# A two-layer gated attention stack: setup rebuilt, and every f32 product of the batches issued whole

## The chip, the cores and the metric

The kernel runs on one core of one Trainium2 chip. The metric is the time of one execution on the device in microseconds (us), the median of several runs. A core has five engines that work side by side and wait for each other by semaphores: TensorE (PE: matrix products; PEld: its weight loads), VectorE (DVE), ScalarE (ACT), GpSimd (POOL) and SyncE (SP, which issues most of the transfers). Products end in PSUM, eight banks of 128 x 512 f32; GpSimd can't reach them.

## The reference

Four batches of 256 tokens with 128 features pass two layers. Each layer adds a gated cross-attention to a context of 512 x 96 and then a gated feed-forward part, both on layer-normed rows:

```python
x = x + tanh(g_xattn[0]) * attention(layernorm(x), ctx, Wq, bq, Wk, bk, Wv, bv)       # "a": one head of 128
x = x + tanh(g_ffn[0])   * fp4_ffn(layernorm(x), w_gate, w_up, w_down)                # "b": 352 hidden, 4-bit grid
x = x + tanh(g_xattn[1]) * attention16(layernorm(x), ctx, ..., W1, b1, W2, b2)        # "c": 16 heads of 8, then an MLP
x = x + tanh(g_ffn[1])   * experts(layernorm(x), Wr, W1, b1, W2, b2)                  # "d": top 1 of 8 experts
```

In "a" the query is (LN(x) Wq + bq) / sqrt(128), the key ctx Wk + bk, the value ctx Wv + bv. In "b" weights and rows are rounded in blocks of 16 to eight magnitudes before each product. All products are f32 in result; the scores of "c" are made of bf16 parts.

## The kernel before, in words

**Order.** Every engine runs one long program, and the order of its steps is written out as a table, PLACES (line 57): a step such as `s0` (scores of the first 128 rows of "a") has one place for each of the four batches. `walk(s)` goes through all steps by place, and each engine issues its share of a step when it comes to it. So the table sets, on every engine, what stands behind what. Between engines only semaphores hold: `Steps` counts one for each group of steps.

**The parts of a batch.** Rows are handled in two halves of 128 (t = 0, 1).

- "a": `ctxT` turns the context (a row of ones is appended for the biases), `k0` makes the keys, `v0` the values, `aT` turns the normed rows, `q0` makes the queries; for each half `s` scores, `pT` turns the probabilities, `pv` multiplies by the values. VectorE takes the maximum (`mx`) and writes the residual `x1`. All of it passes through one bank, psD, so half 1's scores wait for half 0's residual.
- "b": `xq_*` quantizes the rows, `gate`, `up` and `down` are products, `hq_*` quantizes the hidden rows, five VectorE steps and two GpSimd products for each half. All of it passes through one bank, psG: gate, then up once VectorE has read gate, then the next half.
- "c": `k1`, `q1`, `v1`; keys and queries are split into three bf16 parts by ScalarE and GpSimd (`k1_rest`, `k1_mid`, `k1_last`, the same for q1), stored to DRAM (`k1_store`, `q1_store` on SP) and loaded back stacked by head (`load0` to `load3`). `s{g}_{i}` are 32 score products a batch for the maxima, each read by VectorE; `e{g}_{i}` 32 for the exponentials, read by ScalarE; `values{g}` multiply.
- The tail: `oT`, `outT`, `w1`, `w2`, then routing; after the last batch come 15 expert tiles.

The scores of "c" are the long middle. Around them the table weaves "a" and "b" of the later batches and the tails of the earlier ones.

**Products.** `mm4` (line 601) issues an f32 product as four products of 32 output columns each, which land in the four 32-partition quarters of the bank. All f32 products of "a", "b", `k1`, `v0`, `v1`, `q1`, `w1` and `w2` use it. Each instruction leaves two records in the trace. The expert products and all transposes are issued whole (`mm`, line 598).

**Setup.** VectorE clears `pay`, sets rows of ones, clears `v_live`, and ahead of batch 0's layer norm clears the stacks `qs` and `ks` (lines 1618 to 1631). SP loads the first layer's weights, then the quantization weights, then the rest. VectorE quantizes the weights in ten steps: `w_scale` (three), `w_norm`, `w_magic`, `w_add`, `w_sub`, `w_out`; `w_turn` turns them. GpSimd makes the identity and other constants.

Of the kernel before, what the change touches and what calls it, by code (L numbers as in the profile page):

```python
# [58 lines left out]
        (1, 27, 75, 144, "ctxT"), (2, 30, 80, 152, "k0"), (5, 34, 76, 141, "a_stat"), (3, 31, 81, 153, "a_ln"),  # L59
# [7 lines left out]
        (33, 79, 150, 272, "b_stat"), (28, 86, 170, 283, "b_ln"), (37, 92, 168, 292, "xq_amax"),  # L67
        (38, 93, 176, 297, "xq_inv"), (39, 94, 185, 302, "xq_exp"), (40, 95, 189, 306, "xq_magic"),
        (43, 96, 194, 309, "xq_add"), (44, 97, 197, 315, "xq_sub"), (42, 90, 202, 329, "xqT"),
# [7 lines left out]
        (84, 165, 300, 434, "c_stat"), (87, 180, 308, 442, "c_ln"), (88, 184, 316, 454, "cT"),  # L77
# [34 lines left out]
        (390, 499, 619, 656, "dT"), (398, 526, 626, 657, "logit"), (399, 527, 627, 658, "equal"),  # L112
        (408, 528, 628, 659, "prefer"), (422, 529, 644, 660, "first"), (423, 530, 645, 661, "choose"),
        (439, 557, 646, 662, "route"), (440, 558, 647, 663, "gate"), (441, 559, 648, 665, "rank"),
        (504, 562, 641, 667, "dest"),],
}


# [1836 lines left out]
```

## Time and profile before

| | |
|---|---|
| median of 3 runs | 294.0 us (293.79 to 294.99) |
| the profiled execution | 294.97 us, span of its instructions 293.2 us |
| busy | PE 244.3 us (83%), PEld 136.8, DVE 198.3 (68%), ACT 159.8 (55%), POOL 98.9 (34%) |
| chain that ended last | PE 65%, DVE 17%, ACT 8%, issue 5%, POOL 3% |
| its largest lines | PE L599 on psC 12%, psA 11%, psB 11%; PE L604 on psG, psX, psD 6% each; DVE L1500 4% |
| transfers | 31.39 MB, mean 107 GB/s |

The span is the time from the first to the last instruction; the execution's own time has 1.77 us around it. A busy TensorE in these tables is one with a product somewhere in its pipeline, not one at its peak. The chain is followed back from the last instruction, at each step to what released it. L604 is the line inside `mm4`, L599 that inside `mm`.

### The profile page before, as it was taken

To read this page: it belongs to the slowest core of one execution; us is meant where nothing else is said; L and a number is where in the kernel's file an instruction comes from. 1 tells how busy PE (TensorE), PEld (TensorE's weight loads), DVE (VectorE), ACT (ScalarE), POOL (GpSimd) and SP (SyncE) were. 2 spreads that over 40 slices of the span, in tenths; PEclk is the share of its full clock that TensorE was granted. 3 is DMA by queue.
4 is the path that set the end of the run, shared out by engine and by line. 5 is a ranking of instruction groups with operands and counts; after the bars stand their busy time and mean duration, and the time that the engine had idled before them with its cause. 6 is when DMAs were issued, how large, how long until landed. Compare 5 with 4: busy or idle time off the path is not lost.

```text
span 293.2 us, 7314 instructions
## 1 busy us (share of the span) xinstructions
PE 244.3 (83%) x2676; PEld 136.8 (47%) x2676; DVE 198.3 (68%) x521; ACT 159.8 (55%) x375; POOL 98.9 (34%) x224
## 2 busy tenths in 40 slices
PE   2147876666958999999999989999998989889993
PEld 1033541442324454545535655544544444379892
DVE  6854154863699999998989998789964115435542
ACT  2024465344423976676857878567867724046641
POOL 4030161553133632242616237012503021205554
PEclk9999999995799999999999999999999999999998
DMA  4575042365862069341031062312400010486640
GB/s 112 140 185 150 0 136 92 111 205 190 261 136 94 23 213 310 67 134 44 0 99 42 3 145 89 112 31 75 109 4 1 2 36 2 138 269 178 203 127 12
DMA packets 30112, 31.39 MB, mean 107 GB/s; under 512 B 5428, under 2 KB 25067, under 8 KB 30077
## 3 DMA queue, kind: packets, MB, share of 16 engines
q1 hardware_dynamic: 19693, 19.43, 24.5%
q10 hardware_dynamic: 9520, 9.90, 10.3%
q0 software_dynamic: 864, 1.59, 1.6%
q8 instruction: 22, 0.36, 0.5%
q14 instruction: 13, 0.11, 0.1%
HBM read 15.80 MB, written 15.42 MB: 106 GB/s over the span
## 4 chain that ended last, share of the span: by engine, by line
PE 65%; DVE 17%; ACT 8%; issue 5%; POOL 3%; POOLq 0%; ACTq 0%; DVEq 0%
PE psC L599 12%; PE psA L599 11%; PE psB L599 11%; PE psG L599 7%; PE psG L604 6%; PE psX L604 6%; PE psD L604 6%; DVE nmx L1500 4%; ACT pT L1177 2%; PE psX L854 2%; DVE ks L1629 1%; POOL rstd L1724 1%; PE psD L610 1%; POOL q_norm L1744 1%; DVE q_exp L1315 1%
## 5 line engine op out<-in xcount | busy, mean ns | idle before, releaser
L1500 DVE TENSOR_REDUCE nmx<-psB 128x1 f32<-128x512 f32 x128 | 82.0, 683 | 9.9 <-PE psB L599 9.3
L1177 ACT ACTIVATE pT<-psA 128x512 f32<-128x512 f32 x128 | 70.2, 598 | 10.1 <-PE psA L599 8.4
L599 PE MATMUL psB<-ks,qs 112*128 112x512 bf16 x128 | 42.8, 384 | 3.5 <-DVE nmx L1500 2.9
L599 PE MATMUL psA<-qs,ks 115*128 115x256 bf16 x256 | 43.7, 274 | 1.0 <-ACT pT L1177 0.4
L599 PE MATMUL psC<-pT,v_live 128*32 128x256 f32 x512 | 30.9, 382 | 0.7 <-ACT pT L1177 0.4
L599 PEld LDWEIGHTS psA<-qs,ks 115*128 115x128 bf16 x256 | 20.7, 98 | 22.3 <-ACT pT L1177 10.7
L1930 POOL DMA_INDIRECT out_rows<-pT x15 | 14.7, 983 | 24.6 <-DVE pT L1613 22.3
L599 PEld LDWEIGHTS psB<-ks,qs 112*128 112x128 bf16 x128 | 11.5, 97 | 23.6 <-DVE nmx L1500 15.1
L599 PEld LDWEIGHTS psC<-pT,v_live 128*32 128x32 f32 x512 | 15.3, 110 | 13.2 <-issue 4.0
L599 PE MATMUL psG<-k1p,onesb 128*128 128x512 bf16 x72 | 18.5, 380 | 1.4 <-issue 1.4
L1219 ACT ACTIVATE pT<-psA,b_tiles 128x128 f32<-128x128 f32 x32 | 9.1, 368 | 15.0 <-PE psA L599 15.0
L1185 ACT COPY ou<-psC 128x256 f32<-128x256 f32 x16 | 6.0, 372 | 17.9 <-PE psC L599 17.9
L1744 POOL TENSOR_TENSOR q_norm<-hid,q_inv 128x352 f32<-128x352 f32 x8 | 6.3, 787 | 27.4 <-DVE q_inv L1311 27.4
L604 PE MATMUL psG<-guT,xqT 128*32 128x352 f32 x128 | 14.0, 509 | 1.6 <-DVE hid L1385 0.7
L1717 POOL TENSOR_TENSOR ve<-mv,eps_t 128x2 f32<-128x2 f32 x16 | 3.7, 230 | 33.9 <-DVE mv L1285 28.0
L1111 ACT ACTIVATE p<-psD,nmx 128x512 f32<-128x512 f32 x8 | 5.5, 686 | 17.2 <-DVE nmx L1357 17.2
L1734 POOL CAST nmp<-nmx 128x8 bf16<-128x8 f32 x16 | 3.0, 190 | 33.1 <-DVE nmx L1500 33.1
L1875 POOL DMA_INDIRECT row_dram<-pay,desti x8 | 8.2, 1029 | 15.4 <-DVE count L1593 13.8
L604 PE MATMUL psD<-k0T,q0T 128*32 128x512 f32 x64 | 10.8, 750 | 2.3 <-DVE x_all L1371 2.3
L1724 POOL TENSOR_TENSOR rstd<-ve,neg_half 128x2 f32<-128x2 f32 x16 | 12.5, 783 | 0.0
L604 PE MATMUL psD<-v,p0T 128*32 128x128 f32 x256 | 9.5, 294 | 2.6 <-ACT p0T L1117 2.6
L610 PE MATMUL psD<-ident,ln_a 128*128 128x128 f32 x8 | 1.9, 319 | 11.7 <-ACT ln_a L1022 11.7
(225 smaller groups left out, 470.7 us busy)
## 6 DMA issues: line engine op xcount, KB each, us to landing
row_dram<-blank ACTq DMA_DIRECT2D x13, 650.0 KB, 4.2
ks<-k_parts SPq DMA_DIRECT2D x16, 192.0 KB, 3.2
w1s<-in_L_ffn_W SPq DMA_DIRECT2D x11, 256.0 KB, 2.7
pT<-row_dram SPq DMA_DIRECT2D x15, 130.0 KB, 2.9
k_parts<-k1p SPq DMA_DIRECT2D x4, 384.0 KB, 2.7
qs<-q_parts SPq DMA_DIRECT2D x16, 96.0 KB, 3.4
k_parts<-k1p SPq DMA_DIRECT2D x4, 256.0 KB, 3.1
w1s<-in_L_ffn_W ACTq DMA_DIRECT2D x4, 256.0 KB, 4.0
```

Source lines behind the costliest of these rows:

```text
L599: return nc.tensor.matmul(o, l, r, start=start, stop=stop, **k)
L604: last = nc.tensor.matmul(o[32 * j:32 * j + 32, :], l[:, 32 * j:32 * j + 32], r, start=start, stop=stop, skip_group_check=True)
L854: last = nc.tensor.transpose(psX[:, g * P:(g + 1) * P], ou[:, g * LQ + t * P:g * LQ + (t + 1) * P], ident[:, :])
L1111: nc.scalar.activation(p0[:, :], psD[:, :], ACT.Exp, bias=nmx0[:, t:t + 1], accum_out=sum0[:, t:t + 1]).then_inc(*aact.step(b, f"p{t}"))
L1177: nc.scalar.activation(pT[:, o:o + 512], psA[:, (i % 2) * 512:(i % 2) * 512 + 512], ACT.Exp).then_inc(*probs.step(b, f"e{g}_{i}"))
L1185: nc.scalar.copy(ou[:, g * LQ:(g + 1) * LQ], psC[:, 0:LQ]).then_inc(*ou_ready.step(b, f"g{g}"))
L1219: nc.scalar.activation(slot(ehT, k, F, H_RING)[:, c * P:(c + 1) * P], up_bank(k, c), ACT.Gelu, bias=b1_tiles[:, k * FC + c:k * FC + c + 1] ...
L1500: nc.vector.tensor_reduce(nmx[:, col:col + 1], psB[:, (i % 2) * 512:(i % 2) * 512 + 512], AX_X, ALU.max, negate=True).then_inc(*maxima.ste ...
L1724: nc.gpsimd.tensor_tensor(rstd[:, o:o + NT], ve[:, o:o + NT], neg_half[:, :], ALU.pow).then_inc(*steps.step(b, f"{p}_rs"))
L1744: nc.gpsimd.tensor_tensor(q_norm[:, o:o + n].rearrange("p (n i) -> p n i", i=QB), src.rearrange("p (n i) -> p n i", i=QB), wide(q_inv[:, o ...
L1875: nc.gpsimd.indirect_dma_start(row_dram[:, :], bass.IndirectOffsetOnAxis(desti[:, t:t + 1].bitcast(U32), 0), pay[:, t * PAY:(t + 1) * PAY] ...
L1930: nc.gpsimd.indirect_dma_start(out, bass.IndirectOffsetOnAxis(token, 0), slot(eo, k, D), None, bounds_check=T - 1, oob_is_err=False).then_ ...
```

## The change

1. Clears. `v_live`, `pay`, `qs` and `ks` are cleared by GpSimd, in steps `clear_v`, `clear_q`, `clear_k` of the table; VectorE keeps two memsets of ones. The waits for the clears stay (SP's for the stacks, GpSimd's and VectorE's for `v_live` and `pay`).
2. No keys in the first attention. q·k is LN(x) (Wq Wk') ctx' in effect: once, in steps `merge` and `merge2`, the kernel turns Wq and Wk, multiplies them to `qk_w` and makes the bias bq Wk'. `q0` then makes a query of 97 rows, and the scores are taken against the turned context itself. Step `k0` and its copy are gone for all batches.
3. Batch 0's own banks. In batch 0 half 1 of "a" uses bank psC and its own probability tiles, so that the halves do not wait for each other; in "b" gate, up, hqT and down of the halves lie in psG, psA and psB, and up no longer waits for VectorE's read of gate. Batches 1 to 3 keep the old banks and waits.
4. Whole products. `mm4` is gone; each of its places is an `mm`.
5. A new table PLACES for all steps. In batch 0, `w_scale` now stands before `a_stat`, `v0` before `q0`, `k1` before the scores, and both halves' scores before the transposes; `w_norm` to `w_out` before the scores; `s0_0` of batch 0 behind `pT1` of batch 2 (before: behind `s1` of batch 2); `load0`, `load1` and `load2` of batch 0 right behind `q1_store`, with batch 1's `k1_store` between the first two; `clear_v` just before `live`.

```diff
 PLACES = {
     "A": [
-        (1, 27, 75, 144, "ctxT"), (2, 30, 80, 152, "k0"), (5, 34, 76, 141, "a_stat"), (3, 31, 81, 153, "a_ln"),
...
+        (4, 678, 297, 94, "merge"), (5, 306, 423, 93, "merge2"), (153, 310, 469, 665, "clear_v"),
+        (8, 521, 231, 152, "clear_q"), (17, 681, 620, 584, "clear_k"), (2, 31, 81, 159, "ctxT"),
...
+        def half(b, t):
+
+            return (psC, p0_first, p0T_first) if b == 0 and t else (psD, p0, p0T)
+
+        def gate_bank(b, t):
+
+            return psA[:, 512:512 + FI] if b == 0 and t else psG[:, 0:FI]
+
+        def up_of(b, t):
+
+            return (psB if t else psA)[:, 0:FI] if b == 0 else psG[:, 0:FI]
+
+        def hq_bank(b, t):
+
+            return psA[:, 512:1024] if b == 0 and t else psG
+
+        def down_of(b, t):
+
+            return psA[:, 0:D] if b == 0 and t else psG[:, 0:D]
...
-        def mm4(o, l, r, start=True, stop=True):
-
-            for j in range(4):
-                last = nc.tensor.matmul(o[32 * j:32 * j + 32, :], l[:, 32 * j:32 * j + 32], r, start=start, stop=stop,
-                                        skip_group_check=True)
-            return last
...
+            @step("merge")
+            def _(b):
+                if b:
+                    return
+                pe.wait_ge(wk_loaded, 32)
+                pe.wait_ge(wq_loaded, 32)
+                nc.tensor.transpose(psG[:, 0:P], wq0[:, :], ident[:, :])
+                nc.tensor.transpose(psG[:, P:P + DT + 1], wk0[:, :], ident[0:DT + 1, 0:DT + 1]).then_inc(merge_pe, 1)
+
+            @step("merge2")
+            def _(b):
+                if b:
+                    return
+                pe.wait_ge(merge_act, 1)
+                mm(psG[:, 256:256 + DT + 1], qk_t[:, 0:P], qk_t[:, P:P + DT + 1])
+                mm(psG[0:DT + 1, 384:385], qk_t[:, P:P + DT + 1], bq[:, :]).then_inc(merge_pe, 1)
...
                 pe.wait_ge(*aact.after(b, "aT"))
-                mm4(psD[:, 0:LQ], wq0[:, :], lnT[:, :]).then_inc(*ape.step(b, "q0"))
+                mm(psD[:, 0:LQ], qk_w[:, :], lnT[:, :]).then_inc(*ape.step(b, "q0"))
...
-                    pe.wait_ge(*(aact.after(b, "q0") if t == 0 else adve.after(b, "x10")))
-                    mm4(psD[:, :], q0T[:, t * P:(t + 1) * P], k0T[:, :]).then_inc(*ape.step(b, f"s{t}"))
+                    if b == 0:
+                        pe.wait_ge(ones_row, 1)
+                    if b == 0 or t == 0:
+                        pe.wait_ge(*aact.after(b, "q0"))
+                    else:
+                        pe.wait_ge(*hadve[0].after(b, "x1"))
+                    mm(half(b, t)[0][:, :], q0T[0:DT + 1, t * P:(t + 1) * P],
+                        ctxT[:, :]).then_inc(*hape[t].step(b, "s"))
...
                 @step(f"up{t}")
                 def _(b, t=t):
-                    pe.wait_ge(*bdve.after(b, f"u{t}"))
-                    mm4(psG[:, 0:FI], xqT[:, t * P:(t + 1) * P], guT[:, FI:2 * FI]).then_inc(*bpe.step(b, f"up{t}"))
+                    if b:
+                        pe.wait_ge(*bdve.after(b, f"u{t}"))
+                    mm(up_of(b, t), xqT[:, t * P:(t + 1) * P], guT[:, FI:2 * FI]).then_inc(*bpe.step(b, f"up{t}"))
...
             dve.memset(ones_rows[:, :], 1.0).then_inc(ones_done, 1)
-
-            nc.vector.memset(ctxT[DT:DT + 1, :], 1.0).then_inc(v_pad, 1)
-            nc.vector.memset(v_live[:, :], 0.0).then_inc(v_pad, 1)
-            dve.wait_ge(v_pad, 2)
-            nc.vector.memset(v_live[:, :].rearrange("p (n e) -> p n e", e=32)[:, :, DH:DH + 1], 1.0).then_inc(v_pad, 1)
             s = dve_steps(dve)
             def constants(b):
                 if b == 0:
-                    nc.vector.memset(qs[:, :], 0.0).then_inc(stacks_cleared, 1)
-                    nc.vector.memset(ks[:, :], 0.0).then_inc(stacks_cleared, 1)
-                    dve.wait_ge(wq_loaded, 32)
-                    nc.vector.tensor_scalar(bqs[:, 0:1], bq[:, 0:1], float(D) ** -0.5, None,
+                    dve.wait_ge(merge_act, 2)
+                    nc.vector.tensor_scalar(bqs[0:DT + 1, 0:1], psG[0:DT + 1, 384:385], float(D) ** -0.5, None,
                                             ALU.mult).then_inc(bqs_ready, 1)
 
...
+            @step("clear_v")
+            def _(b):
+                if b:
+                    return
+                nc.gpsimd.memset(v_live[:, :], 0.0).then_inc(v_pad, 1)
+                pool.wait_ge(v_pad, 1)
+                nc.gpsimd.memset(v_live[:, :].rearrange("p (n e) -> p n e", e=32)[:, :, DH:DH + 1],
+                                 1.0).then_inc(v_pad, 1)
+                nc.gpsimd.memset(pay[:, :], 0.0).then_inc(pay_clear, 1)
+
+            @step("clear_q")
+            def _(b):
+                if b == 0:
+                    nc.gpsimd.memset(qs[:, :], 0.0).then_inc(stacks_cleared, 1)
+
+            @step("clear_k")
+            def _(b):
+                if b == 0:
+                    nc.gpsimd.memset(ks[:, :], 0.0).then_inc(stacks_cleared, 1)
...
```

## Rows read from the trace of the kernel before

**Rows 1.** Busy time by stage: us, then PE, PEld, DVE, ACT, POOL (instructions), clock, DMA, GB/s.
```profile
0.00:37.50 37.50, 18.05 (x190) 9.20 (x190) 20.81 (x30) 10.69 (x22) 9.00 (x27) 1.00 0.44 115
37.50:86.00 48.50, 34.65 (x471) 16.46 (x471) 30.21 (x95) 22.26 (x53) 19.42 (x38) 0.89 0.57 170
86.00:231.00 145.00, 139.03 (x1574) 71.74 (x1574) 122.49 (x304) 103.68 (x225) 50.35 (x136) 1.00 0.28 81
```

**Rows 2.** The same view, two shorter stretches.
```profile
70.00:80.00 10.00, 9.28 (x91) 3.39 (x92) 4.17 (x11) 4.71 (x12) 2.57 (x4) 0.67 0.74 235
...
100.00:180.00 80.00, 78.18 (x933) 40.92 (x932) 73.55 (x185) 58.34 (x131) 31.93 (x80) 1.00 0.36 105
```

**Rows 3.** Timeline 0 to 18 us: start us, duration us, engine, line, operation, tiles [idle before].
```profile
0.93 0.21 POOL L1891 MEMSET ident<- 128x128 f32 x1
...
4.89 0.32 POOL L1913 MEMSET blank<- 128x260 f32 x1
...
6.81 0.57 SPq L498 DMA_DIRECT2D pT<-in_L_ffn_w_down  x1
...
8.05 3.47 DVE L1629 MEMSET ks<- 115x4096 uint32 x1 [0.80 <-issue]
...
11.45 1.31 DVE L1445 TENSOR_REDUCE pT<-pT 128x70 f32<-128x1120 f32 x1
...
13.67 0.30 DVE L1285 BATCH_NORM_AGGREGATE mv<-stat 128x2 f32<-128x6 f32 x2
...
16.69 0.71 POOL L1727 TENSOR_TENSOR shift<-neg_mean,rstd 128x2 f32<-128x2 f32 x1
```

**Rows 4.** Timeline 20 to 38 us, batch 0's first attention.
```profile
20.50 1.96 PE L604 MATMUL psX<-wv,ctxT 97*32 97x128 f32 x32
...
22.21 1.96 PE L604 MATMUL psD<-k0T,q0T 128*32 128x512 f32 x8
...
31.09 1.57 PE L604 MATMUL psD<-k0T,q0T 128*32 128x512 f32 x8 [0.54 <-DVE x_all L1371]
...
33.56 1.08 PE L604 MATMUL psX<-wv,ctxT 97*32 97x128 f32 x32
...
37.12 0.35 DVE L1371 SCALAR_TENSOR_TENSOR x_all<-psD,rt,x_in 128x128 f32<-128x128 f32 x1 [2.48 <-PE psD L604]
```

**Rows 5.** Timeline 47 to 64 us, batch 0's FFN.
```profile
47.72 0.80 PE L604 MATMUL psG<-guT,xqT 128*32 128x352 f32 x8 [0.27 <-DVE u L1378]
...
48.65 0.52 DVE L1385 SCALAR_TENSOR_TENSOR hid<-u,psG 128x352 f32<-128x352 f32 x1 [0.39 <-PE psG L604]
...
51.38 1.29 DVE L1315 TENSOR_SCALAR q_exp<-q_norm 128x352 int32<-128x352 int32 x1 [0.27 <-POOL q_norm L1744]
...
58.27 0.35 DVE L1315 TENSOR_SCALAR q_exp<-q_norm 128x352 int32<-128x352 int32 x1 [0.90 <-POOL q_norm L1744]
...
63.83 0.35 DVE L1391 SCALAR_TENSOR_TENSOR x_in<-psG,tg,x_all 128x128 f32<-128x128 f32 x1 [1.72 <-PE psG L604]
```

**Rows 6.** Chain that ended last: start us, us on the chain, engine, tile, line, count.
```profile
109.14 1.01 PE psX L604 x32
...
116.78 0.99 PE psD L604 x8
...
264.59 0.89 PE psC L599 x8
```

**Rows 7.** Groups by line and shape, weight loads: busy us, mean ns | idle before.
```profile
L599 PEld LDWEIGHTS psC<-w2e,pT 128*128 128x128 f32 x64 | 7.8, 192 | 0.4 <-issue 0.2
...
L604 PEld LDWEIGHTS psX<-ff_w,hT 128*32 128x32 f32 x128 | 3.3, 110 | 1.3 <-ACT hT L1196 0.7 <-issue 0.6
```

**Rows 8.** Busy time of line 604 alone, by stage (PE, PEld, clock, DMA, GB/s).
```profile
86.00:231.00 145.00, 29.80 (x580) 14.19 (x576) 1.00 0.28 81
```

**Rows 9.** Timeline of SP's transfers, 66 to 86 us.
```profile
72.74 2.29 SPq L457 DMA_DIRECT2D q_parts<-q1p  x3
...
79.75 0.30 SPq L465 DMA_DIRECT2D qs<-q_parts  x1
```

More of the change, by code:

```diff
@@ L739, in _ @@
                     pe.wait_ge(*hpool.after(b, f"hq{t}_out"))
-                    pe.wait_ge(*bdve.after(b, "h1" if t == 0 else "x20"))
+                    if b:
+                        pe.wait_ge(*bdve.after(b, "h1" if t == 0 else "x20"))
                     for c in range(3):
                         w = min(P, FI - c * P)
-                        last = nc.tensor.transpose(psG[0:w, c * P:(c + 1) * P],
+                        last = nc.tensor.transpose(hq_bank(b, t)[0:w, c * P:(c + 1) * P],
                                                    hq[:, t * FI + c * P:t * FI + c * P + w], ident[:, :])
@@ L756, in _ @@
             def _(b):
+                if b == 0:
+                    pe.wait_ge(*bdve.after(b, "x20"))
                 pe.wait_ge(*bact.after(b, "c_ln1"))
@@ L1051, in _ @@
                        lambda t: pay[:, t * PAY:t * PAY + D], dact, tpool)
-            for name, dst in (("ctxT", ctxT[0:DT, :]), ("k0", k0T[:, :])):
-                @step(name)
-                def _(b, name=name, dst=dst):
-                    act.wait_ge(*ape.after(b, name))
-                    if name == "ctxT" and b:
-                        act.wait_ge(*kv_pe.after(b - 1, "v1"))
-                    nc.scalar.copy(dst, psD[0:dst.shape[0], :]).then_inc(*aact.step(b, name))
+            @step("ctxT")
+            def _(b):
+                act.wait_ge(*ape.after(b, "ctxT"))
+                if b:
+                    act.wait_ge(*kv_pe.after(b - 1, "v1"))
+                    act.wait_ge(*hape[1].after(b - 1, "s"))
+                nc.scalar.copy(ctxT[0:DT, :], psD[0:DT, :]).then_inc(*aact.step(b, "ctxT"))
+            @step("merge")
+            def _(b):
+                if b:
+                    return
+                act.wait_ge(merge_pe, 1)
+                nc.scalar.copy(qk_t[:, :], psG[:, 0:P + DT + 1]).then_inc(merge_act, 1)
+            @step("merge2")
+            def _(b):
+                if b:
+                    return
+                act.wait_ge(merge_pe, 2)
+                act.wait_ge(consts, CONSTS)
+                nc.scalar.copy(qk_w[:, 0:DT + 1], psG[:, 256:256 + DT + 1]).then_inc(merge_act, 1)
             @step("v0")
@@ L1108, in _ @@
                 def _(b, t=t):
-                    act.wait_ge(*adve.after(b, f"mx{t}"))
-                    act.wait_ge(*ape.after(b, f"s{t}"))
-                    nc.scalar.activation(p0[:, :], psD[:, :], ACT.Exp, bias=nmx0[:, t:t + 1],
-                                         accum_out=sum0[:, t:t + 1]).then_inc(*aact.step(b, f"p{t}"))
+                    bank, p, _ = half(b, t)
+                    act.wait_ge(*hadve[t].after(b, "mx"))
+                    act.wait_ge(*hape[t].after(b, "s"))
+                    nc.scalar.activation(p[:, :], bank[:, :], ACT.Exp, bias=nmx0[:, t:t + 1],
+                                         accum_out=sum0[:, t:t + 1]).then_inc(*haact[t].step(b, "p"))
                 @step(f"pT{t}")
                 def _(b, t=t):
-                    act.wait_ge(*ape.after(b, f"pT{t}"))
-                    nc.scalar.copy(p0T[:, :], psD[:, :]).then_inc(*aact.step(b, f"pT{t}"))
+                    bank, _, pt = half(b, t)
+                    act.wait_ge(*hape[t].after(b, "pT"))
+                    nc.scalar.copy(pt[:, :], bank[:, :]).then_inc(*haact[t].step(b, "pT"))
                 @step(f"gate{t}")
@@ L1121, in _ @@
                     act.wait_ge(*bpe.after(b, f"gate{t}"))
-                    nc.scalar.activation(th[:, :], psG[:, 0:FI], ACT.Tanh, scale=0.5).then_inc(*bact.step(b, f"th{t}"))
+                    if b == 0 and t:
+                        act.wait_ge(*bdve.after(b, "u0"))
+                    nc.scalar.activation(th[:, :], gate_bank(b, t), ACT.Tanh, scale=0.5).then_inc(*bact.step(b, f"th{t}"))
                 @step(f"hqT{t}")
@@ L1126, in _ @@
                     act.wait_ge(*bpe.after(b, f"hqT{t}"))
-                    nc.scalar.copy(hqT[:, 0:2 * P], psG[:, 0:2 * P])
+                    if b == 0 and t:
+                        act.wait_ge(*bpe.after(b, "down0"))
+                    bank = hq_bank(b, t)
+                    nc.scalar.copy(hqT[:, 0:2 * P], bank[:, 0:2 * P])
                     nc.scalar.copy(hqT[0:FI - 2 * P, 2 * P:3 * P],
-                                   psG[0:FI - 2 * P, 2 * P:3 * P]).then_inc(*bact.step(b, f"hqT{t}"))
+                                   bank[0:FI - 2 * P, 2 * P:3 * P]).then_inc(*bact.step(b, f"hqT{t}"))
             @step("w_turn")
@@ L1377, in _ @@
                     dve.wait_ge(*bact.after(b, f"th{t}"))
-                    nc.vector.scalar_tensor_tensor(u[:, :], th[:, :], 1.0, psG[:, 0:FI], ALU.add,
+                    if b == 0 and t:
+                        dve.wait_ge(*bdve.after(b, "h0"))
+                    nc.vector.scalar_tensor_tensor(u[:, :], th[:, :], 1.0, gate_bank(b, t), ALU.add,
                                                    ALU.mult).then_inc(*bdve.step(b, f"u{t}"))
```

131 lines of the change are left out of this document (74 added, 57 removed), and 90 rows, old and new, of the table PLACES.

## The prediction, made before the changed kernel ran

> **What bounds the kernel now.** I read the busy table by stage first, then the chain of waits, then the timelines. By stage [rows 1] the program has three parts that the change can reach. Up to 37.5 us, which is batch 0's first attention, no engine is half busy except VectorE (20.8 of 37.5 us). From 37.5 to 86, batch 0's FFN and the start of batches 1 and 2, TensorE works 34.7 of 48.5 us. Both are latency: one dependent step after another. From 86 to 231 TensorE works 139.0 of 145 us and VectorE 122.5. At its densest, 100 to 180 us, TensorE is busy 78.2 of 80 and VectorE 73.6, so TensorE binds and VectorE has only 8% to give [rows 2]. After 231 come the last tail and the experts; of them the change touches two product groups.
>
> In the first stage the timeline shows where the time goes. VectorE clears the score stacks until 8.05 + 3.47 = 11.5 us, the weight quantization starts at 11.45, and the statistics of the first layer norm are aggregated only at 13.67 + 0.30 = 13.97 [rows 3]. Then one PSUM bank is passed through all steps of the two 128-row halves in turn; the second half's residual is written at 37.12 + 0.35 = 37.47 [rows 4]. TensorE is slow there: the same 32 records take 1.96 us at 20.50 and 1.08 at 33.56 [rows 4], which is the lower of its two levels (1.2 GHz) until about 32 us, though the clock column prints 1.00.
>
> **Part 1, the first attention: -6.5 us.** I lay the new order out with the durations of before, at the lower level where before had it.
> VectorE no longer clears; it waits for the quantization weights. Their last transfer is issued until 6.81 + 0.57 = 7.4 and has landed by 11.45, when VectorE first reads it [rows 3]; I take the middle, 9.4. From there to the aggregated statistics were 13.97 - 11.45 = 2.5, and the steps are the same, with the query bias (one small step, 0.1 to 0.2) between: 12.1 instead of 13.97. To the end of the shift 16.69 + 0.71 - 13.97 = 3.4, with the same VectorE steps beside it: 15.5.
> From the shift's end, 17.40, to the first half's scores at 22.21 were 4.8 us [rows 3, 4], in which TensorE made the transposes, the query product and the values. The new order has the values before the query and the keys' product ahead of the scores. The keys' 512 columns take 0.89 issued whole (part 4), twice that at the lower level, 1.8: the scores start at 15.5 + 4.8 + 1.8 = 22.1. The order has eaten the 2 us won at the head. But both halves' scores now follow each other, 1.8 each: 25.7. From the end of the second half's scores, 31.09 + 1.57 = 32.66, to its residual at 37.47 were 4.8 us [rows 4]; ScalarE now also has the first half's copy and a cast in between, of which 0.5 shows: 31.0, against 37.47.
> What wins is that the second half's chain stands in its own bank beside the first's. Bounds: -8, if the clock rises early enough that the three 1.8 us products take half, less the slower head; -4.5 if the weights land just before 11.45.
> The removed key product, its copy and the merge products cost the path nothing: the merge (two transposes, two products, two copies) stands between the context's transposes and 11.2, where VectorE first needs it and TensorE has nothing else.
>
> **GpSimd's clears.** GpSimd cleared 128 elements in 0.21 us and 260 in 0.32 [rows 3], 0.85 ns each. The stacks are then 1.8 and 3.5 us if counted in words, as VectorE's row does, 3.5 and 7.0 if counted in 2-byte elements. I take the longer, and it is hidden: the query stack, 3.5 us behind the constants (4.89 + 0.32), is done by 9.5 while GpSimd would wait until 12; the key stack runs from 15.5 to 22.5, behind it stand batch 1's statistics (needed after 32) and the key split (its input is ready at 24). SP now waits for the clears until 22.5 in place of 11.5; behind it stand the ones rows, the expert weights (needed after 231) and the key store (ready at 30). The value clears come late, in a stage where GpSimd works 50.4 of 145 us [rows 1]. So 0. The upper bound is from rows in which the two engines stop each other: one masking step took 1.29 us at 51.38 beside a GpSimd subtraction and 0.35 at 58.27 alone [rows 5]. If each of the four VectorE steps beside the key clear held it up by that 0.9, it would end at 26 and the key split with it, about +1.5.
> The Trainium skill's "SBUF — State Buffer" (Who interferes with whom) has a rule on this: a VectorE step with two SBUF inputs collides with GpSimd only where GpSimd reads. By it the key clear, which only writes, meets none of the two-input quantization steps beside it, and the sum stays. No run here shows a GpSimd clear beside such a step.
>
> **Part 2, batch 0's FFN in own banks: -1.9 us.** Today the up product waits for VectorE to read gate: it starts at 47.72 and its hidden rows end at 48.65 + 0.52 = 49.17 [rows 5]. With a bank of its own it runs beside the tanh, and the hidden rows follow VectorE's read at once: 48.65 - 47.72 = 0.9 goes, 0.95 with the semaphore's way. From 49.17 to the second half's residual (63.83 + 0.35 = 64.18) are 15.0 us [rows 5]. The GpSimd key split of batch 1 that stretched the masking step by 0.94 moves from places 51 and 52 to 109 and 110, behind this stage: -0.95 more. The other steps are as many as before, and late next is VectorE itself, which holds both halves' quantization and batch 1's maxima. Bounds 0, where the new order's small constants (`b12`) ahead of the second half's quantization take it back, and -3.
>
> **Part 3, from batch 0's FFN to the first scores: 0.** This stage is 64.2 to about 86 and its steps stay: query product, split, store, reload, batch 1's FFN with its one bank, batch 2's attention. One key product and its copy go, the new order puts batch 2's second transposes ahead of the scores. On SP batch 1's key store now stands behind the reload of batch 0, which waits for the query store: issued at 72.74, the reload only at 79.75 [rows 9]. Bounds -1.5 and +3.
>
> **Part 4, products issued whole, after 86: -2.8 us.** Today each f32 product is four column quarters, two records each. In the chain a group of 32 quarter records of 128 columns took 1.01 us, and 8 of 512 columns 0.99 [rows 6]. The experts already issue whole products: 8 records, four products of 128 columns, take 0.89 in a row [rows 6], 111 ns a record; by columns one of 512 is 0.89 as well. So about 0.12 us is saved a group, 12%. Of 29.8 us of such work after 86 [rows 8] that is 3.6, and one key product of 1.0 goes: 4.6. VectorE's 8% of slack and the order's fixed alternation let only part through; I take 60%: -2.8. Bounds 0 and -5. From 231 to 257 two such groups save another 0.2.
>
> **Sum.** -6.5 - 1.9 + 0 - 2.8 - 0.2 = -11.4. The profiled execution took 294.97 (span 293.2, 1.77 around it), and would take 283.6. The median of the runs is 294.0, 0.97 below the profiled one, so **282.6 us**.
>
> **Rivals.**
> A, the lead is partly lost on the way (chance 0.22). The key split of batch 1 waits behind the query split on GpSimd, its store behind the reload on SP, and ScalarE's key copy of batch 2, just ahead of the scores, waits for that store. With a store and reload of 7.0 us [rows 9] that costs up to 3, and an order that was laid out for other latencies as much again: 282.6 + 5.5 = 288. For it: VectorE and TensorE are near full and any hole is kept. Against: the loads of the next groups are also moved up.
> B, TensorE falls to its lower level for longer (0.10). It was granted 0.67 at 70 to 80 us [rows 2], after a stretch in which it worked half the time. With quarter records gone it works still less. Ten us of products on the path at the lower level cost 5 to 8 more: 289.
> C, slower than before (0.08): whole weight loads show. A whole f32 load took 192 ns against 110 for a quarter [rows 7]. In the experts' rows they are hidden behind the stream. If they are not hidden between groups of different shape, the 580 records after 86 [rows 8] become about 143 and each adds up to 0.19: +27. From 11.4 / 143 = 0.08 us a record the kernel is no faster; with half of a load showing it is 282.6 + 13.7 = 296.
> The Trainium skill's "TensorE: Matmul & The Clock Gate" (LDWEIGHTS) counts a load by its columns, so a whole one four times a quarter's; by its formula P / 1.2 that is 107 ns against 27, an estimate. Rows 7 agree in the direction, not in the ratio.
> D, the front's gain doesn't reach the end at all, because the first scores start no earlier (0.07): only parts 4 and the tail's 0.2 remain, 291.
>
> **How the numbers follow.** The forecast has 0.53, its own range 279 to 286. A measurement of this kernel can tell 0.5%, 1.5 us, from no change. Faster than 292.5: the forecast, A, B and 0.02 of D, 0.87. Within 0.5%: 0.05 of D, where 291 turns out a little worse, and 0.01 of C, 0.06. Slower than 295.5: the rest of C, 0.07. The range takes in the bounds of parts 1 and 4 below and A and B above: 276.5 to 290.5.
>
> **What would show it.** Right: statistics aggregated near 12, batch 0's second residual near 31, its FFN's residual near 56, the first scores' maxima near 77 to 79, 8 whole records in 0.9 us, the last of batch 3's scores near 210. Wrong: a first score near 86 (D), TensorE at 0.67 or below beyond 80 us (B), idle time of TensorE ended by its own weight loads (C), ScalarE waiting for the key store (A).

## The result, and the profile after

The changed kernel takes **285.1 us** (median of 4, 281.1 to 286.3) against 294.0: ratio 0.962 [0.951, 0.973]. Beside the later experiments it took 285.7 (6 runs, 281.6 to 288.3), ratio 0.972 [0.967, 0.977]. Ratios leave out executions over 1.5% above the fastest (two of the first four, four of the six of run 4); over the first four it is 0.970. Predicted were 282.6 us and 276.5 to 290.5. The profiled execution took 285.46 us with a span of 282.3, so 3.2 us lie around the span, not the 1.8 of before.

The same view by stage as [rows 1], its last row cut at 220 us, since everything ends some 11 us sooner; the columns are the same:

```profile
0.00:37.50 37.50, 19.17 (x83) 13.66 (x84) 17.12 (x41) 12.63 (x29) 23.26 (x40) 0.97 0.51 141
37.50:86.00 48.50, 37.52 (x168) 22.44 (x167) 33.42 (x100) 21.08 (x53) 18.20 (x35) 0.85 0.49 157
86.00:220.00 134.00, 129.29 (x1120) 74.38 (x1123) 112.18 (x290) 100.27 (x220) 49.51 (x132) 1.00 0.28 84
```

GpSimd has gone from 9.0 to 23.3 us in the first stage (the clears of the stacks are 10.4 of it), VectorE from 20.8 to 17.1. TensorE still works 96% of the third.

The head of the timeline, to be read beside [rows 3]: quantization from 9.36, ended by the weights' transfer and no longer by a clear; statistics aggregated at 11.94; GpSimd's two clears; and one of the two-input VectorE steps that run beside the second clear:

```profile
5.63 3.51 POOL L1867 MEMSET qs<- 115x4096 bf16 x1
...
9.36 1.32 DVE L1516 TENSOR_REDUCE pT<-pT 128x70 f32<-128x1120 f32 x1 [7.26 <-DMA pT<-in_L_ffn_w_down]
...
11.64 0.30 DVE L1353 BATCH_NORM_AGGREGATE mv<-stat 128x2 f32<-128x6 f32 x2
...
14.67 0.72 POOL L1793 TENSOR_TENSOR shift<-neg_mean,rstd 128x2 f32<-128x2 f32 x1
15.32 6.92 POOL L1872 MEMSET ks<- 115x8192 bf16 x1
...
16.73 1.32 DVE L1545 TENSOR_TENSOR pT<-pT 128x1120 f32<-128x1120 f32 x1
```

TensorE and VectorE in the first attention, beside [rows 4]. Both halves' scores follow each other at the lower level (1.7 to 1.9 us), and from 25.5 on the transposes take 0.66 and the products 1.13, which is the upper one. The clock column prints 1.00 from 15 to 35 us, before and after, so here and below the level of this stage is read from the durations:

```profile
16.90 1.91 PE L629 MATMUL psX<-wv,ctxT 97*128 97x128 f32 x8
...
21.99 1.91 PE L629 MATMUL psD<-ctxT,q0T 97*128 97x512 f32 x2
23.70 1.68 PE L629 MATMUL psC<-ctxT,q0T 97*128 97x512 f32 x2
25.50 0.66 PE L633 MATMUL psD<-ident,p 128*128 128x128 f32 x4
...
28.55 1.13 PE L629 MATMUL psC<-v,pT 128*128 128x128 f32 x8
```

```profile
29.78 0.35 DVE L1439 SCALAR_TENSOR_TENSOR x_all<-psC,rt,x_in 128x128 f32<-128x128 f32 x1 [0.32 <-PE psC L629]
...
42.07 0.52 DVE L1455 SCALAR_TENSOR_TENSOR hid<-u,psA 128x352 f32<-128x352 f32 x1
...
44.79 0.34 DVE L1383 TENSOR_SCALAR q_exp<-q_norm 128x352 int32<-128x352 int32 x1 [0.36 <-POOL q_norm L1810]
...
55.56 0.35 DVE L1461 SCALAR_TENSOR_TENSOR x_in<-psA,tg,x_all 128x128 f32<-128x128 f32 x1 [0.71 <-PE psA L629]
```

The second fence is VectorE: the second half's residual of the attention, batch 0's first hidden rows, the masking step that took 1.29 us in [rows 5], and the residual of the FFN. The score maxima give the rest; this view lists one operation's durations (ns, min/median/max) and its first and last start, of before and, in the next fence, of after:

```profile
L1500 DVE TENSOR_REDUCE nmx<-psB x128: 627/681/693, 86.4 to 220.4; 128x1 f32<-128x512 f32 x128
```

```profile
L1571 DVE TENSOR_REDUCE nmx<-psB x128: 627/680/692, 77.0 to 208.9; 128x1 f32<-128x512 f32 x128
```

As a ladder, with the lead of the changed kernel over the kernel before at each step (ends of the steps, starts for the maxima):

| step | before | after | lead | predicted |
|---|---|---|---|---|
| statistics aggregated | 13.97 | 11.94 | 2.0 | 1.9 |
| second residual, attention | 37.47 | 30.13 | 7.3 | 6.5 |
| first hidden rows, batch 0 | 49.17 | 42.59 | 6.6 | 7.5 |
| second residual, FFN | 64.18 | 55.91 | 8.3 | 8.4 |
| first score maxima | 86.4 | 77.0 | 9.4 | 8.4 |
| last score maxima | 220.4 | 208.9 | 11.5 | 11.2 |
| span | 293.2 | 282.3 | 10.9 | 11.4 |

### The profile page after: what moved, and what is told of

Read it like the earlier page. It is cut to its first block, busy times and chain, and to the rows that moved or that the text cites. A ratio compares the mean times of both kernels' runs of the same rounds, so it can differ in the third digit from the quotient of the medians.

```text
span 282.3 us, 5488 instructions
## 1 busy us (share of the span) xinstructions
PE 237.6 (84%) x1759; PEld 149.9 (53%) x1762; DVE 186.6 (66%) x516; ACT 156.8 (56%) x373; POOL 111.1 (39%) x230
## 3 DMA queue, kind: packets, MB, share of 16 engines
q10 hardware_dynamic: 9520, 9.90, 10.4%
## 4 chain that ended last, share of the span: by engine, by line
PE 48%; DVE 19%; ACT 13%; POOL 7%; issue 6%; SPq 3%; DMA 2%; POOLq 1%; DVEq 0%; ACTq 0%
PE psC L629 12%; PE psB L629 8%; PE psA L629 8%; PE psG L629 6%; ACT pT L1245 6%; PE psX L629 6%; DVE nmx L1571 6%; PE psD L629 3%; SPq L528 2%; POOL rstd L1790 1%; DMA pT<-row_dram 1%; DVE hid L1455 1%; ACT ln_a L1067 1%; PE psD L633 1%; DMA pT<-in_L_ffn_w_down 1%
## 5 line engine op out<-in xcount | busy, mean ns | idle before, releaser
L629 PE MATMUL psA<-qs,ks 115*128 115x256 bf16 x256 | 44.5, 274 | 2.7 <-ACT pT L1245 1.6
L629 PE MATMUL psB<-ks,qs 112*128 112x512 bf16 x128 | 45.4, 399 | 1.5 <-DVE nmx L1571 1.1
L629 PEld LDWEIGHTS psB<-ks,qs 112*128 112x128 bf16 x128 | 12.4, 99 | 18.2 <-DVE nmx L1571 11.4
L629 PE MATMUL psG<-k1p,onesb 128*128 128x512 bf16 x69 | 17.7, 379 | 1.5 <-issue 1.4
L1816 POOL TENSOR_TENSOR hid<-q_add,q_scale 128x352 f32<-128x352 f32 x8 | 6.3, 788 | 17.8 <-DVE q_add L1397 17.8
L629 PE MATMUL psX<-wv,ctxT 97*128 97x128 f32 x64 | 10.4, 316 | 2.5 <-ACT v_all L1151 2.2
L629 PE MATMUL psG<-guT,xqT 128*128 128x352 f32 x26 | 10.9, 503 | 1.1 <-DVE hid L1455 0.7
L629 PEld LDWEIGHTS psX<-wv,ctxT 97*128 97x128 f32 x64 | 9.5, 225 | 3.7 <-ACT ln_a L1067 2.4
L1173 ACT ACTIVATE p<-psD,nmx 128x512 f32<-128x512 f32 x7 | 4.8, 687 | 11.9 <-DVE nmx L1425 11.9
```

The costliest lines, as they stand in the source:

```text
L629: return nc.tensor.matmul(o, l, r, start=start, stop=stop, **k)
L1173: nc.scalar.activation(p[:, :], bank[:, :], ACT.Exp, bias=nmx0[:, t:t + 1], accum_out=sum0[:, t:t + 1]).then_inc(*haact[t].step(b, "p"))
L1816: nc.gpsimd.tensor_tensor(dst.rearrange("p (n i) -> p n i", i=QB), q_add[:, o:o + n].rearrange("p (n i) -> p n i", i=QB), wide(q_scale[:, ...
```

## The experiments

My theory was that of the prediction: what each part wins arrives at the end. The rivals were a lead lost on the way, whole loads eating what whole products save, and TensorE's level. The query without keys and the new order were not tested alone. The merge products cost nothing that shows: they end at 7.3 us, and TensorE's next product waits for the layer norm until 16.4. Milestones below are those of the ladder, read from each run's profiled execution.

**1. Quarter products again, everything else as changed.** At all eleven places:

```
-  mm(psX[:, :], wk1[:, :], ctxT[:, :])
+  mm4(psX[:, :], wk1[:, :], ctxT[:, :])      # four column quarters, as before
```

> The changed kernel with every f32 product of the batches issued as four column quarters again; order, banks and clears as changed. Theory (part 4 is worth 2.8 us after the first scores and 0.2 in the tail, nothing in the first 37 us, where both forms take 1.9 us at the lower level): about 288 us against 285.1 for the changed kernel, ratio to the kernel before about 0.98; the first scores' maxima stay near 77 and the last of batch 3's come near 212. Rival 1, whole weight loads (190 ns against 110) give back what the fewer records save: 285, ratio 0.970, same end of the scores. Rival 2, the order was laid out for whole products and TensorE has no room for the longer ones: 4.6 us or more, 290, ratio 0.986.

286.6 us, ratio 0.971 [0.966, 0.976]. First maxima at 77.3, last at 210.3: 133.0 us between them against 131.9. Whole products are worth 1.1 us there, less than half of what I expected, and 0.3 us ahead of it (one profile each).

**2. Whole products in the kernel before.** `mm4` issues one product instead of four.

> The kernel before with only its f32 products issued whole; order, banks and clears as before. Theory: part 4 is independent of the rest, 291 us against 294.0, ratio 0.990, with the scores ending 2 to 3 us earlier and the first scores unchanged near 86. Rival 1, nothing is won without room on VectorE, which is at 92 percent between 100 and 180 us: 294, ratio 1.00. Rival 2, whole loads show between groups of different shape: over 295.5, and TensorE's idle time names its own weight loads.

290.2 us, ratio 0.987 [0.983, 0.991]: the size as expected, the place not. Between first and last maxima 134.0 became 132.1, so 1.9 us; but the first maxima came at 82.6 instead of 86.4. In the first attention of this profile TensorE reaches the upper level sooner; beside [rows 4], where the scores at 31.09 still took 1.57:

```profile
22.37 1.72 PE L603 MATMUL psD<-k0T,q0T 128*128 128x512 f32 x2
25.76 0.66 PE L608 MATMUL psD<-ident,p 128*128 128x128 f32 x4 [1.67 <-ACT p L1109]
...
28.83 1.13 PE L603 MATMUL psD<-k0T,q0T 128*128 128x512 f32 x2 [0.51 <-DVE x_all L1369]
```

So in the old order about half of what part 4 won lies where I had written nothing (by the medians 4.0 us, of which 1.9 are between the maxima). How much of it is only the moment of this one execution (run 7) is not shown. Together 1 and 2 show that the parts overlap: alone it wins 4.0 us, on top of the rest 0.9 by the medians beside the later experiments.

**3. All clears back on VectorE**, in the old order ahead of the quantization.

```
+  nc.vector.memset(qs[:, :], 0.0).then_inc(stacks_cleared, 1)      # and ks, v_live, pay
...
-  nc.gpsimd.memset(qs[:, :], 0.0).then_inc(stacks_cleared, 1)
```

> The changed kernel with all clears (value stack, payload, query and key stacks) back on VectorE at its start, as in the kernel before. Theory (GpSimd's clears cost the path nothing): the quantization of the weights starts at 11.5 instead of 9.4 and the first layer norm's statistics are aggregated near 14.0 instead of 11.9, and this 2 us stays to the end: 287 us against 285.1, ratio to before 0.977. Rival, the late value clear on GpSimd (2.4 us on the chain of waits of the changed kernel at 85 to 88 us) and the key clear ahead of the key split cost as much as VectorE wins: 285 or less, ratio 0.970 or below, although the statistics come 2 us later.

286.8 us, ratio 0.974 [0.970, 0.978]. Statistics at 13.98, second residual 33.15 (30.13), first maxima 80.1 (77.0), last 211.5 (208.9), span 284.8 (282.3). The 2.0 us of the head grow to 3.0, since the level also rose later in this profile (transposes at 29.23 in 1.12, against 26.97 in 0.66), and 2.5 of them arrive. Between first and last maxima it is 131.4 against 131.9 us, so the late value clear, which stands on the changed kernel's chain of waits (1.75 us at 85.14 for `v_live`), costs at most 0.5.

**4. One bank for the first attention.** The scores of the second half wait for the first half's residual again; p and its transposes keep their own buffers.

```
-  return (psC, p0_first, p0T_first) if b == 0 and t else (psD, p0, p0T)
+  return (psD, p0_first, p0T_first) if b == 0 and t else (psD, p0, p0T)
...
-  if b == 0 or t == 0:      # scores wait only for the query
+  if t == 0:
...                          # and in PLACES: s1 from 22 to 28.2, pT1 from 27 to 28.4, behind pv0
```

> The changed kernel with the second half of batch 0's first attention back in the bank of the first half: its scores wait for the first half's residual, its buffers in SBUF stay its own. Theory (the own bank is the main term of the first 37 us): the first half's residual comes 1.7 us earlier (27.1) since no second score product stands in front, then 6.4 us as in the kernel before from the second half's scores to its residual: 33.5 instead of 30.1, and this 3.4 us stays to the end: 288.5 us against 285.1, ratio to before 0.982. Rival, the lead of this stage is mostly lost before the end, because stores, reloads and batch 1's work set the first scores: under 1 us, 286 or less, ratio 0.973 or below.

293.9 us, from 288.8 to 294.3, beside 294.2 for the kernel before; ratio 0.988 [0.980, 0.995]. By the medians this undoes nearly the whole gain. The second residual comes at 37.91, 4.4 us later than I had worked out, because in this profile the sparser chain stays at the lower level throughout:

```profile
27.24 2.05 PE L629 MATMUL psD<-v,p0T 128*128 128x128 f32 x8 [0.77 <-ACT p0T L1180]
29.89 2.05 PE L629 MATMUL psD<-ctxT,q0T 97*128 97x512 f32 x2 [0.60 <-DVE x_all L1439]
33.53 1.11 PE L633 MATMUL psD<-ident,pT 128*128 128x128 f32 x4 [1.59 <-ACT pT L1173]
35.41 2.05 PE L629 MATMUL psD<-v,pT 128*128 128x128 f32 x8 [0.77 <-ACT pT L1180]
```

**5. The same with unread products in TensorE's gaps**, to part the bank from the level.

```
+  def warm(n):                                   # before aT: 24; before pT0, pv0, s1, pT1, pv1: 5, 2, 2, 5, 2
+      for _ in range(n):
+          mm(psA[:, 0:P], ident[:, :], ident[:, :])
```

> The run with the first attention's second half back in the first half's bank (293.9 us, second residual at 37.9), with the same unread products in TensorE's gaps: 24 ahead of the layer norm's transposes, 16 between the steps of the two halves. Theory (of the 8.8 us that one bank cost, about 4 are products and transposes at the lower level, the rest is the longer chain): second residual near 33.5, 289.5 us, ratio to before 0.984. Rival 1, the chain alone is the loss: 37 and 293, 0.996. Rival 2, the clock alone: 30.5 and 286, 0.972.

288.3 us, ratio 0.979 [0.975, 0.983], second residual at 34.00. Until 23 us its products are as slow as in the first profile of the changed kernel, in spite of the 24 (granted clock 0.66 from 15 to 25 us); the same three steps then run at the upper level:

```profile
21.62 1.91 PE L629 MATMUL psD<-ctxT,q0T 97*128 97x512 f32 x2
...
28.30 1.10 PE L629 MATMUL psD<-ctxT,q0T 97*128 97x512 f32 x2 [0.17 <-DVE x_all L1457]
...
30.99 0.66 PE L633 MATMUL psD<-ident,pT 128*128 128x128 f32 x4 [0.48 <-ACT pT L1191]
...
32.42 1.13 PE L629 MATMUL psD<-v,pT 128*128 128x128 f32 x8 [0.32 <-ACT pT L1198]
```

Of the 7.8 us by which one bank delays this residual (37.91 against 30.13), 3.9 are the level and 3.9 the longer chain, one profile each; in this run and in the first profile of the changed kernel the level rose at about the same time, between 23 and 25.5 us.

**6. The changed kernel with 24 such products** from 7.1 us on, ahead of the layer norm's transposes.

> The changed kernel with 24 products of the identity by itself (128 columns, f32) that nobody reads, in TensorE's idle stretch from 7.3 to 16.4 us. Theory (TensorE's lower level until 25 us costs the first chain, and the level follows what the engine did before): values, query, key product and scores run at 0.9 to 1.1 us instead of 1.7 to 2.1, the second half's residual comes near 27 instead of 30.1 and the whole is 282 us against 285.1, ratio to before 0.959. Rival 1, the level doesn't follow such products: residual at 30, 285, 0.970. Rival 2, they end too late and hold up the first transposes: residual after 30, 286 or more.

282.9 us, from 282.2 to 289.4 (two of six above 289, at a mean granted clock of 0.928 against 0.958 to 0.964), ratio 0.961 [0.957, 0.964]. Second residual 27.59, first maxima 75.8, last 207.9: 2.5 us won, 1.0 to 1.3 of it left further on. The scores run at the upper level:

```profile
20.05 1.02 PE L629 MATMUL psD<-ctxT,q0T 97*128 97x512 f32 x2
```

**7. The changed kernel again, unaltered.**

> The changed kernel itself, unaltered, beside the runs below, for its spread. Theory (the moment at which TensorE reaches its upper level in the first attention differs between executions: the run with the FFN in one bank had the same first 30 us of work and its second residual at 27.7 instead of 30.1): 283 to 287 us, and the residual of the profiled one between 27.5 and 30.5, products of the scores at 1.7 to 1.9 us where it is late and near 1.1 where it is early. Rival, the spread comes from later stages: the residual stays at 30.1 within 0.2.

285.7 us, from 281.6 to 288.3. The profiled one is the 281.6, and its second residual is at 27.65. The instructions are the same as in the first profile; the level rose at 20, not at 25:

```profile
18.53 1.06 PE L629 MATMUL psD<-lnT,qk_w 128*128 128x256 f32 x2
20.05 1.12 PE L629 MATMUL psX<-ctxT,wk 97*128 97x512 f32 x2 [0.46 <-ACT wq L1309]
21.01 1.02 PE L629 MATMUL psD<-ctxT,q0T 97*128 97x512 f32 x2
21.87 1.02 PE L629 MATMUL psC<-ctxT,q0T 97*128 97x512 f32 x2
```

Those 2.5 us are found at every later step (span 279.7 against 282.3). This execution, and run 8's with its early rise, are each the fastest of their six, so much of the kernel's spread is probably this moment; runs with different moments are best compared stage by stage. So compared, the products of run 6 were not free: with the same second residual its first maxima came at 75.8, here at 74.4; from 30 to 40 us the granted clock was 0.66 there and 0.83 here.

**8. One bank for batch 0's FFN**, with the waits of the other batches.

```
-  return (psB if t else psA)[:, 0:FI] if b == 0 else psG[:, 0:FI]
+  return psG[:, 0:FI]                            # likewise gate, hidden transposes, down
...
```

> The changed kernel with batch 0's FFN back in one bank: up waits for VectorE's read of gate, the second half's gate for the first half's hidden rows, and so on, as in the other batches; the order and the place of the key split stay as changed. Theory (own banks are worth the 0.95 us of the up product in each half, the other 0.95 of part 2 came from the moved key split): hidden rows 1 us later (43.6 instead of 42.6), second half's residual up to 2 us later (57.5 instead of 55.9), and it stays to the end: 286.5 us against 285.1, ratio to before 0.974. Rival 1, nothing, because VectorE holds this stage: 285, 0.970. Rival 2, as in the run with one bank in the first attention the sparser TensorE also falls to its lower level, and the loss is 4 us or more: 289, 0.983.

286.2 us, ratio 0.974 [0.971, 0.978]. Its level also rose early (residual at 27.72), so it is compared with run 7: first hidden rows 40.86 against 39.95, FFN's second residual 56.54 against 53.28, first maxima 77.8 against 74.4, span 282.6 against 279.7. Own banks are worth 3.2 us in the stage, and 2.9 arrive. By the medians alone (0.5 us) this would not have been seen.

**9. Statistics first.** The lead of the head can be had further: the input lands by 4 us, so the statistics go ahead of the quantization, batch 0's scores between its steps, the clears, counted in 4-byte elements, behind the first rstd, and ScalarE's weight copies of the second layer behind the first attention.

```
-  (9, 19, 77, 134, "a_stat")   (3, 610, 273, 363, "w_scale")   (21, 56, 112, 209, "s0")
+  (2.5, 30.8, 77, 134, "a_stat")   (6.5, 610, 273, 363, "w_scale")   (12.2, 56, 112, 209, "s0")   # 18 places of 17 steps in all
```

> The changed kernel with batch 0's layer norm statistics ahead of the weight quantization on VectorE (the input has landed by 4.6 us; the changed kernel aggregates at 11.9), batch 0's scores between the quantization steps, the clears right behind the first rstd on GpSimd and counted in 4-byte elements, the weight copies of the second layer behind the first attention. Theory (the first 37 us are one chain of dependent steps, and what it gains arrives at the end): second half's residual near 21.5 instead of 30.1, gate of batch 0 near 31 instead of 40, 277 us, ratio to before 0.944. Rival 1, the weight quantization becomes late for the FFN and holds its gate: 3 us won, 282, 0.960. Rival 2, TensorE stays longer at its lower level since the work starts sparser: 284 or more, 0.967.

283.3 us, ratio 0.964 [0.961, 0.967]. The second residual comes at 24.16, 6.0 us earlier, the first hidden rows 2.3, the first maxima 0.6. One loss is in the head itself. VectorE's small quantization steps with one input, 0.20 us in the changed kernel, stand still beside GpSimd's clears and end with them (the reduction ahead of them, at 9.22, also runs beside a clear and keeps its 1.32). The first fence is VectorE, the second GpSimd, whose clears end at 12.24 and 14.04:

```profile
10.58 1.72 DVE L1521 TENSOR_SCALAR pT<-pT 128x70 f32<-128x70 f32 x1
12.33 1.76 DVE L1522 TENSOR_SCALAR pT<-pT 128x70 f32<-128x70 f32 x1
```

```profile
8.73 3.51 POOL L1876 MEMSET ks<- 115x4096 f32 x1
12.19 1.85 POOL L1862 MEMSET v_live<- 128x2048 f32 x1
```

**10. The stacks cleared on VectorE before the weights land, the key split's end behind the quantization of the FFN input**, batch 0's first scores and `w_out` further ahead, the rest as in 9.

> The run with the statistics first (283.3 us), with its two visible losses mended: the query and key stacks are cleared on VectorE before the weights land, instead of on GpSimd beside VectorE's single-input steps (which then took 1.7 us instead of 0.2), the first half's maximum is taken ahead of the magic step, and the key split's end is moved behind batch 0's quantization of the FFN input (it stood in front of it on GpSimd for 2.2 us). Theory (the lead of 6 us was lost in these places): second residual near 21, first gate near 31.5 instead of 37.2, first scores' maxima near 70.5, 278 us, ratio to before 0.945. Rival, whatever is won ahead of the FFN is lost to TensorE's lower level between 30 and 85 us: residual near 21, but first scores' maxima near 75 and 282, 0.959.

282.1 us, ratio 0.954 [0.950, 0.959]. Second residual 22.12, first hidden rows 36.11, but the second ones 45.44 and the first maxima 75.2: the rival's end, though not by its cause alone: ScalarE waits 4.25 us for the landing of a key store here too (run 11).

**11. The same with 18 unread products** in the gaps.

> The run before this one with unread products of the identity by itself in TensorE's gaps: 4 ahead of the first transposes, 3 ahead of the layer norm's, 1 each ahead of the query product, the scores and the first transposes of the probabilities, 8 in the wait ahead of batch 1's values. Theory (the lower level is what is left of the loss): second residual near 19, first scores' maxima near 68, 276 us, ratio to before 0.938. Rival 1, so few products don't change the level: as the run before, 278, 0.945. Rival 2, they stand in the way: 280 or more, 0.952.

280.3 us, ratio 0.949 [0.944, 0.954]: the lowest median here. First hidden rows 33.57, 9.0 us ahead of the changed kernel's; second ones 44.03, 3.6 ahead. ScalarE shows what stands between:

```profile
37.20 0.59 ACT L1153 COPY k1T<-psX 128x512 f32<-128x512 f32 x1 [4.73 <-DMA k_parts<-k1p]
```

Batch 1's key copy waits for the landing of batch 0's key store, whose buffer it reuses, and batch 0's second gate stands behind it on TensorE.

**12. Batch 1's key product and values behind that gate.** Place 55 becomes 65.2, 62 becomes 65.4, and the middle of the key split moves from 46.1 to 33.2.

> The run with the statistics first and the unread products (280.3 us), in which the lead of 9 us over the changed kernel at the first hidden rows (33.6 instead of 42.6) was 3.6 us at the second ones (44.0 instead of 47.6): batch 1's key copies on ScalarE waited 4.7 us for the landing of batch 0's key store, and TensorE's second gate stood behind batch 1's values, which wait for these copies. Here batch 1's key product and values are moved behind the second half's gate and up, and the middle part of batch 0's key split ahead of the FFN's copies. Theory (this one wait took the lead): second hidden rows near 39, first scores' maxima near 69.5, 276 us, ratio to before 0.937. Rival, the query store and reload and batch 1's layer norm set the first scores anyway: hidden rows near 39, first scores near 73, 280, 0.949.

281.0 us, ratio 0.953 [0.948, 0.958]. The second hidden rows come at 39.27, as expected, and nothing is won, as the rival had it (first maxima 74.2, in run 11 73.7): VectorE then stands before batch 1's first residual, whose product is queued behind the moved values.

```profile
39.38 0.16 DVE L1457 TENSOR_TENSOR rt<-rs,tg 128x1 f32<-128x1 f32 x1
43.68 0.35 DVE L1461 SCALAR_TENSOR_TENSOR x_all<-psD,rt,x_in 128x128 f32<-128x128 f32 x1 [4.14 <-PE psD L629]
```

The wait is not removed, only met at another step. An order in which batch 1 doesn't need these values so early was not tried.

## Why the prediction was right, point by point

**Part 1 (-6.5; measured -7.3).** The head was right to 0.2 us. The parallel halves win, as run 4 shows, but half of what they win in these profiles is TensorE's level (run 5). I took all three 1.8 us products at the lower level and an earlier rise as the bound of -8; the first profile is like that, and in run 7 the rise came 5 us earlier and the residual 9.8 us ahead of before, outside my bound. The key product's cost for the scores' start was right (21.99 against 22.1).

**GpSimd's clears (0; measured at most 0.5).** The price in 2-byte elements (3.5 and 7.0 us) was right: 3.51 and 6.92; in 4-byte elements the same stacks take 1.80 and 3.51 (run 9). The two-input steps beside the clear kept their 1.32 us, so the upper bound of 1.5 did not come. But I weighed the wrong half of the matter. The Trainium skill's "SBUF — State Buffer" (Who interferes with whom) says that VectorE in a two-port mode contends with GpSimd, and that the one that comes second is blocked for the whole instruction. Run 9 agrees, with 1.72 and 1.76 us instead of 0.20 beside a clear, though no row shows the mode. The changed order has none of these steps beside a clear; another order would have paid. And it has a loss of the other direction, which the kernel before has too and I overlooked: GpSimd's `rstd` of batch 0 takes 2.07 us, beside VectorE's quantization and ending with one of its steps, and 0.69 elsewhere; `shift` behind it ends with the next, 0.72 us against 0.20. Both are on the chain, so up to 1.9 us of the head are this; in run 9, where no such step runs beside them, they take 0.73 and 0.19.

```profile
12.52 2.07 POOL L1790 TENSOR_TENSOR rstd<-ve,neg_half 128x2 f32<-128x2 f32 x1
...
13.81 0.74 DVE L1531 TENSOR_SCALAR pT<-pT 128x1120 int32<-128x1120 int32 x1
...
14.59 0.74 DVE L1533 TENSOR_SCALAR pT<-pT 128x1120 f32<-128x1120 f32 x1
...
31.44 0.69 POOL L1790 TENSOR_TENSOR rstd<-ve,neg_half 128x2 f32<-128x2 f32 x1
```

**Part 2 (-1.9; measured -0.9).** From the attention's second residual to the FFN's it is 25.8 us against 26.7: inside the bounds, half of the forecast, and by other terms. The up product beside the tanh is worth 0.8, as said (run 8 against run 7, 13.1 against 12.3 us from the attention's residual to the hidden rows). The masking step did fall from 1.29 to 0.34, but the moved key split wins nothing that shows: in run 8, with one bank and the split moved, hidden rows to residual take 15.7 us, not less than the 15.0 of before. The other own banks win 2.3 us there (run 7: 13.3), which I had counted as nothing. What I also missed is a loss ahead of the hidden rows: in spite of the 0.8 they come 12.5 us behind the attention's residual, before 11.7. The quantized rows are ready at 36.83 + 0.62 = 37.45, but TensorE turns them only at 39.00, behind batch 1's values, which run at the lower level (granted clock 0.66 from 35 to 40 us), and behind the turning of the weights. Before, it turned them as soon as they came. GpSimd's row is the first, TensorE's the next three; the second fence is of before.

```profile
36.83 0.62 POOL L1816 TENSOR_TENSOR xq<-q_add,q_scale 128x256 f32<-128x256 f32 x1 [1.65 <-DVE q_add L1397]
...
35.18 1.98 PE L629 MATMUL psX<-wv,ctxT 97*128 97x128 f32 x8 [2.23 <-ACT v_all L1151]
...
37.38 1.45 PE L633 MATMUL psA<-ident,pT 128*128 128x128 f32 x6
...
39.00 0.38 PE L633 MATMUL psG<-ident,xq 128*128 128x128 f32 x2
```

```profile
44.77 0.44 PE L610 MATMUL psG<-ident,xq 128*128 128x128 f32 x2 [0.39 <-POOL xq L1750]
```

**Part 3 (0; measured -1.1),** inside its bounds. From the FFN's second residual to the first maxima it is 21.1 us in both profiles of the changed kernel, 22.2 before. The granted clock is lower than before at 60 to 70 us (0.70 against 0.82) and higher at 70 to 80 (0.81 against 0.67).

**Part 4 (-2.8; measured -2.1, of which whole products 1.1 to 1.9).** The term that was mis-sized. From one group's start to the next without idle time, gate and up fell mostly from 0.73 to 0.60 us, down from 0.80 to 0.67, the 512-column products from 0.97 to 1.00 down to 0.86 to 0.96: about the predicted 0.12. But four products of 128 columns took 0.89 to 1.00 instead of 0.90 to 1.02, mostly near the upper end of both. A likely reason, not shown, is that the 190 ns load of the next weights often doesn't fit behind two records of 111, which would be rival C in small. The tail took 0.6 us more instead of 0.2 less; why is open.

**The rivals.** A: the view of waits lists one of ScalarE on a key store, 1.6 us (group, what it waited for, us in total, times, longest), but from 40 to 250 us none is on the chain. In run 11, where the lead was larger, it had become 4.7 us and was.

```profile
ACT k1T L1135 <- DMA k_parts<-k1p: 1.6, 1, 1.6
```

B: the level mattered at 16 to 25 us. From 77 to 82 us the granted clock was 0.50, before 1.00, which is near my sign for B; but from 86 on it is 1.00, and part 3 came out 1.1 us shorter, so the 5 to 8 us did not come. D: the first maxima came 9.4 us earlier, all of the front's gain.

The sum was right in part by luck: part 1 gave 0.8 us more than forecast and part 3 1.1 more, part 2 1.0 less, part 4 0.7 less and the tail 0.8 less. And the lower end of the range, 276.5, does not follow from the bounds of parts 1 and 4, which lead to 278.9.

The forecast lies 2.5 us below the median. 0.5 of it are in the span (last row of the ladder) and 1.4 around it; the other 0.6 come from the last step: I took off the 1.0 by which the profiled execution of before stood above its median, and that of after stands only 0.4 above its own.

## What to carry to other kernels

In a stage of dependent steps a PSUM bank of its own for each half can be worth more than the products it lets overlap, because a denser TensorE can also reach its upper level sooner: here 3.9 of 7.8 us. Unread products in an idle stretch did the same in run 6, not in the first 23 us of run 5, and later stages gave part of it back. Price a lead at the step where the next store, reload or reused buffer is met, not where it is won: leads of 6 and 9 us shrank to 0.6 and 3.3 at the first scores. Where executions differ by the moment of such a rise, compare two profiles that share it, and the stages, before the medians.

## What the runs showed of the hardware that was not expected

The moment at which TensorE reaches its upper level differs by 5 us between executions of one kernel, with the same instructions ahead of it. In the order before it came sooner in the profile with whole products (scores at 28.83 in 1.13 us, against 31.09 in 1.57), though at the lower level the values take as long (1.92 against 1.96); with one profile each, the cause is not shown. A small f32 `tensor_scalar` on VectorE stood still for 1.7 us beside a clear by GpSimd that only writes, while a reduction and the layer norm's statistics (0.49 us at 19.45) kept their times. GpSimd's `rstd` took three times as long, 2.07 us, beside VectorE's quantization.
